# Attention with a two-choice mixture of experts: the expert weights and slot clears asked for step by step, the last chunk's routing stages drawn together, routed weights for two tiles at once

## What was changed

Four parts.

- The gate and the constants are asked for by ScalarE's own queue at step 97; their copies move from step 100 to step 105. The four up parts are split at steps 109, 114, 119 and 124.
- SyncE walks on through attention with a wait for the scores at every step from 97, and asks one by one for the up parts, the clears (steps 106 to 128), the rows (131, 133, 135) and, as the units free the space, for 16 single experts' up weights of 352 KB (five from step 113, six from 129, five from 145) and three parts of the down weights (experts 10 to 12, 13 to 15, 0 to 1). Two parts (experts 2 to 5, 6 to 9) remain after the last score.
- The fourth chunk's stages move: both choices behind item 5's split, the rank product behind down(5), tile counts behind item 6, slots behind item 7, experts behind item 8; row moments and rows stand behind their items' splits instead of ahead.
- Routed weights and places are made for two tiles at a time, and the wait for the store of four tiles back moves from `route` to `take`.

```diff
+    UP_EACH = 5
+    UP_LOAD_AT = tuple(FREE_AT + UP_EACH * q for q in range(4))
+    UP_SPLIT_AT = tuple(FREE_AT + 12 + UP_EACH * q for q in range(4))
+    CLEAR_AT = tuple(FREE_AT + 9 + 2 * i for i in range((SLOTS + RING - 1) // RING))
+    ROWS_AT = tuple(FREE_AT + 34 + 2 * c for c in range(LAST_C))
+
+    EXPERT_UP_AT = tuple(first_step[UNITS - 3] + 1 + 3 * e for e in range(5)) + \
+        tuple(first_step[UNITS - 2] + 1 + 2 * e for e in range(6)) + tuple(first_step[UNITS - 1] + 1 + 2 * e for e in range(5))
...
+            def load_up(q):
+
+                if q:
+                    sp.wait_ge(weights_low, q + 1)
+                sp.dma_start(up_raw, t["s_up"][:, q // 2, q % 2, :]).then_inc(shared_loaded, 16)
...
+            def load_expert_up(e):
+                sp.dma_start(w_up[:, e], t["w_up"][:, e]).then_inc(experts_loaded, 16)
+
+            def load_expert_down(e0, e1):
+                sp.dma_start(w_dn[:, e0:e1], t["w_dn"][:, e0:e1]).then_inc(experts_loaded, 16)
...
+                if FREE_AT <= s < NS:
+                    sp.wait_ge(pe_scores, GH * s)
+                if s in UP_LOAD_AT:
+                    load_up(UP_LOAD_AT.index(s))
+                if s in CLEAR_AT:
+                    clear_slots(CLEAR_AT.index(s))
+                if s in ROWS_AT:
+                    load_rows(ROWS_AT.index(s))
+                if s in EXPERT_UP_AT:
+                    load_expert_up(EXPERT_UP_AT.index(s))
+                if s == first_step[UNITS - 2] + 10:
+                    load_expert_down(10, 13)
+                if s == first_step[UNITS - 2] + 12:
+                    load_expert_down(13, EXPERTS)
+                if s == first_step[UNITS - 1]:
+                    sp.dma_start(dn_raw, t["s_dn"]).then_inc(shared_loaded, 16)
+                if s == first_step[UNITS - 1] + 11:
+                    load_expert_down(0, 2)
+
             sp.wait_ge(weights_low, 6)
             sp.dma_start(x_tok[LAST_C], t["x"][LAST_C * CH:, :].rearrange("(i p) n -> p i n", p=P)).then_inc(tokens_loaded, 16)
             sp.wait_ge(pe_scores, GH * NS)
-            for e in range(0, EXPERTS, 4):
-                sp.dma_start(w_up[:, e:e + 4], t["w_up"][:, e:e + 4]).then_inc(experts_loaded, 16)
-                sp.dma_start(w_dn[:, e:e + 4], t["w_dn"][:, e:e + 4]).then_inc(experts_loaded, 16)
+            load_expert_down(2, 6)
+            load_expert_down(6, 10)
...
-                    if h == 3 and s == FREE_AT + 3:
+                    if h == 3 and s == FREE_AT:
+
+                        act.dma_start(gate_raw, t["gate"]).then_inc(small_loaded, 16)
+                        act.dma_start(consts, t["consts"]).then_inc(small_loaded, 16)
+                    if h == 3 and s == FREE_AT + 8:
                         act.wait_ge(small_loaded, 32)
...
-            after_hide = {0: (last_moments,), 1: (last_rows,), 2: (room_left,), 5: (scale_probs, first_choice), 6: (second_choice,)}
-            after_low = {2: (low_last_rows,), 3: (copy_last_logits,), 4: (last_softmax,), 8: (late_tiles,), 9: (late_slots,), 10: (experts_of,)}
...
+                if n == 5:
+                    scale_probs(1)
+                    first_choice(1)
+                    second_choice(1)
+                if n == 6:
+                    late_tiles()
+                if n == 7:
+                    late_slots()
+                if n == 8:
+                    experts_of()
                 if n % NG == 0 and n:
                     take_shared(n // NG - 1)
...
+            def route(j, n, r, j0):
+
+                at = slice(j0 % (2 * RING), j0 % (2 * RING) + n)
+                rows = xg[:, r:r + n]
+                for k in range(n):
+                    dve.wait_ge(xg_loaded[r + k], loads_of(j + k, j0 + k))
+                for k, op in enumerate((ALU.is_equal, ALU.not_equal)):
+                    nc.vector.tensor_tensor(which[:, at, k], rows[:, :, BEST], expert_f[:, 0, bass.ds(j, n)], op).then_inc(route_step, 1)
+                dve.wait_ge(route_step, 2 * j + 2)
+                nc.vector.tensor_tensor(part_w[:, at], which[:, at], rows[:, :, WEIGHTS:ROW], ALU.mult).then_inc(route_step, 2)
+                nc.vector.scalar_tensor_tensor(out=dest[:, at], in0=which[:, at, 1], scalar=float(S), in1=rows[:, :, TOKEN],
+                                               op0=ALU.mult, op1=ALU.add).then_inc(routed, 2)
+                dve.wait_ge(route_step, 2 * j + 4)
+                nc.vector.tensor_tensor(weight[:, at], part_w[:, at, 0], part_w[:, at, 1], ALU.add).then_inc(routed, 2)
+
+            def take(j, r, j0):
                 if j0 >= RING:
 
                     dve.wait_ge(ys_stored[r], loads_of(j, j0) - 16)
-                dve.wait_ge(xg_loaded[r], loads_of(j, j0))
...
             def slot_tile(j, r, j0):
-                route(j, r, j0)
+                if j0 % 2 == 0:
+                    route(j, min(2, SLOTS - j0), r, j0)
```

More of the change, by code:

```diff
@@ L288, in build_program @@
                                             for n, name in enumerate(("var_eps2", "rstd2", "neg_mean", "shift")))
-        part_w = lay("part_w", late, 34880, [P, RING, TOP_K])
-        weight, second = lay("weight", late, 34888, [P, RING]), lay("second", late, 34896, [P, RING])
-        dest = lay("dest", late, 34904, [P, RING], I32)
+        part_w = lay("part_w", late, 34880, [P, 2 * RING, TOP_K])
+        which = lay("which", late, 34896, [P, 2 * RING, TOP_K])
+        weight = lay("weight", late, 34912, [P, 2 * RING])
+        dest = lay("dest", late, 34920, [P, 2 * RING], I32)
         ident = sb("ident", [P, P])
@@ L440, in loads_of, with pairs_of @@
             return (j - j0) * (16 // RING) + 16 * (j0 // RING + 1)
+        def pairs_of(j, j0, back=0):
+            return 2 * j + (4 - 2 * (j0 % 2) - 2 * back)
         LEAD = RING + 2
@@ L1233, in _ @@
                 up_shared(n)
-                if n in after_up:
-                    after_up[n]()
+                if n == 2:
+                    turn_last_rows()
+                if n == 3:
+                    last_logits()
+                if n == 4:
+                    turn_last_logits()
                 if n == 1:
@@ L1239, in _ @@
                     down_shared(n - 1)
+                if n == 6:
+                    last_ranks()
             def turn_rows(j, r, par, j0):
@@ L1681, in take_shared @@
                                             y_ps[two].rearrange("p (i n) -> p i n", i=2), ALU.add).then_inc(shared_taken, 1)
-            after_hide = {0: (last_moments,), 1: (last_rows,), 2: (room_left,), 5: (scale_probs, first_choice), 6: (second_choice,)}
-            after_low = {2: (low_last_rows,), 3: (copy_last_logits,), 4: (last_softmax,), 8: (late_tiles,), 9: (late_slots,), 10: (experts_of,)}
             for n in range(SHARED):
                 wide_hide(n)
-                for stage in after_hide.get(n, ()):
-                    stage(1) if stage in (scale_probs, first_choice, second_choice) else stage()
+                if n == 3:
+                    room_left()
@@ L1689, in _ @@
                 split_hidden(n)
-                for stage in after_low.get(n, ()):
-                    stage()
+                if n == 0:
+                    last_moments()
+                if n == 1:
+                    last_rows()
+                if n == 2:
+                    low_last_rows()
+                if n == 3:
+                    copy_last_logits()
+                if n == 4:
+                    last_softmax()
+                if n == 5:
+                    scale_probs(1)
+                    first_choice(1)
+                    second_choice(1)
@@ L1697, in route @@
+            def take(j, r, j0):
                 if j0 >= RING:
                     dve.wait_ge(ys_stored[r], loads_of(j, j0) - 16)
-                dve.wait_ge(xg_loaded[r], loads_of(j, j0))
-                own, best_of = expert_f[:, 0, bass.ds(j, 1)], xg[:, r, BEST:BEST + 1]
-                for k, op in enumerate((ALU.is_equal, ALU.not_equal)):
-                    nc.vector.scalar_tensor_tensor(out=part_w[:, r, k:k + 1], in0=best_of, scalar=own,
-                                                   in1=xg[:, r, WEIGHTS + k:WEIGHTS + k + 1], op0=op, op1=ALU.mult)\
-                      .then_inc(route_step, 1)
@@ L1706, in route @@
-                nc.vector.tensor_scalar(second[:, r:r + 1], best_of, own, float(S), ALU.not_equal, ALU.mult)\
-                  .then_inc(route_step, 1)
-                dve.wait_ge(route_step, 3 * j + 3)
-                nc.vector.tensor_tensor(weight[:, r:r + 1], part_w[:, r, 0:1], part_w[:, r, 1:2], ALU.add).then_inc(routed, 1)
-                nc.vector.tensor_tensor(dest[:, r:r + 1], second[:, r:r + 1], xg[:, r, TOKEN:TOKEN + 1], ALU.add)\
-                  .then_inc(routed, 1)
-            def take(j, r, j0):
```

58 lines of the change are left out of this document (22 added, 36 removed).

## The program it belongs to

```python
q = (x @ Wq); c = x @ Wkv_down; k = c @ Wk_up; v = c @ Wv_up      # 16 heads, rope on 12 of 16 values
x = layernorm(x + softmax(mask(q k^T / 4)) v)
weights, indices = top_k(softmax(x @ gate_w.T), 2)
y = sum over e of swiglu(x, w1[e], w3[e], w2[e]) * (weight of e for the token, or 0)
z = swiglu(x, sw1, sw3, sw2)
out = layernorm(x + y + z)
```

## The kernel as it stood

| | us |
|---|---|
| median of 3 runs | 838.95 (837.67 to 840.08) |
| the profiled execution | 838.23, its span 836.5 |
| mean granted TensorE clock in it | 0.931 of full speed |
| TensorE busy | 720.1 (86%) |
| VectorE busy | 577.2 (69%) |
| ScalarE busy | 396.4 (47%) |
| GpSimd busy | 243.6 (29%) |

### Its profile

The page is one execution under the profiler, slowest core; times in us unless marked ns, Lnnn a source line. Parts: engine busy times, 40 slices in busy tenths (PEclk is TensorE's granted clock), DMA queues, the critical chain, the costliest instruction groups (busy, mean ns, idle before and its releaser), DMA issues.

```text
span 836.5 us, 13801 instructions
## 1 busy us (share of the span) xinstructions
PE 720.1 (86%) x4150; PEld 473.3 (57%) x4151; DVE 577.2 (69%) x1402; ACT 396.4 (47%) x848; POOL 243.6 (29%) x321
## 2 busy tenths in 40 slices
PE   4579899999999999999799999999839599999920
PEld 3467675664755666466355565544728466666610
DVE  6745779878789877776688888636616566665645
ACT  3125465555665756576466666668213122222203
POOL 6317172431261043107011010101650323333323
PEclk9659899999999999999899999999979799999965
DMA  4764315250051105001514800002950223333244
GB/s 130 170 158 109 97 40 139 80 130 20 2 128 51 52 1 138 16 1 39 132 43 123 263 2 1 20 2 69 318 207 2 83 77 94 97 95 95 82 170 157
DMA packets 43783, 75.96 MB, mean 91 GB/s; under 512 B 6004, under 2 KB 23668, under 8 KB 42860
## 3 DMA queue, kind: packets, MB, share of 16 engines
q1 hardware_dynamic: 36396, 57.75, 25.3%
q0 software_dynamic: 4896, 13.67, 4.8%
q10 hardware_dynamic: 2432, 3.80, 1.3%
HBM read 41.91 MB, written 32.93 MB: 89 GB/s over the span
## 4 chain that ended last, share of the span: by engine, by line
PE 64%; DVE 12%; issue 9%; DMA 6%; POOL 3%; ACT 3%; SPq 1%; ACTq 1%; another core or an unknown queue 1%; POOLq 0%; DVEq 0%
PE banks_ps L1055 15%; PE banks_ps L1112 14%; PE banks_ps L1092 12%; PE banks_ps L1152 7%; PE banks_ps L1188 5%; DVE mx L1318 4%; PE banks_ps L970 2%; PE banks_ps L1060 2%; PE banks_ps L1247 1%; ACT probs L857 1%; PE banks_ps L1165 1%; DMA q_stack<-kq_split 1%; DVE base L1739 1%; PE banks_ps L1176 1%; DMA token_y<-ys,dest 1%
## 5 line engine op out<-in xcount | busy, mean ns | idle before, releaser
L857 ACT ACTIVATE probs<-banks_ps 128x512 f32<-128x512 f32 (+3 forms) x640 | 302.4, 546 | 189.8 <-PE banks_ps L1092 173.8
L1318 DVE TENSOR_REDUCE mx<-banks_ps 128x1 f32<-128x512 f32 (+3 forms) x576 | 307.8, 593 | 72.4 <-PE banks_ps L1055 71.6
L1055 PE MATMUL banks_ps<-k_stack,q_stack 96*128 96x512 f32 (+3 forms) x832 | 251.2, 366 | 11.2 <-issue 5.6
L1092 PE MATMUL banks_ps<-q_stack,k_stack 98*128 98x512 f32 (+3 forms) x640 | 242.3, 397 | 17.3 <-ACT probs L857 11.4
L1055 PEld LDWEIGHTS banks_ps<-k_stack,q_stack 96*128 96x128 f32 x832 | 151.8, 202 | 89.8 <-issue 34.5
L1092 PEld LDWEIGHTS banks_ps<-q_stack,k_stack 98*128 98x128 f32 x640 | 122.7, 195 | 54.4 <-ACT probs L857 31.5
L1112 PE MATMUL banks_ps<-probs,v_ones 128*17 128x512 f32 (+3 forms) x1280 | 136.6, 543 | 1.1 <-POOL probs L709 0.9
L709 POOL TENSOR_SCALAR_AFFINE_SELECT probs<-probs 128x512 f32<-128x512 f32 x64 | 40.9, 639 | 325.0 <-ACT probs L857 324.8
L767 POOL DMA_INDIRECT token_y<-ys,dest x47 | 45.6, 970 | 96.8 <-DVE ys L1716 53.1
L1152 PE MATMUL banks_ps<-w_up_sb,xg_t 128*128 x188 | 67.9, 484 | 0.3 <-DVE hidden L1650 0.3
L1112 PEld LDWEIGHTS banks_ps<-probs,v_ones 128*17 128x17 f32 x1280 | 29.5, 98 | 67.5 <-issue 36.8
(11 more groups left out here) (182 smaller groups left out, 727.8 us busy)
## 6 DMA issues: line engine op xcount, KB each, us to landing
kq_split<-kq_stage SPq DMA_DIRECT2D x96, 128.0 KB, 2.4
k_stack<-kq_split SPq DMA_DIRECT2D x8, 768.0 KB, 6.2
q_stack<-kq_split SPq DMA_DIRECT2D x32, 192.0 KB, 4.9
xg<-slot_x SPq DMA_DIRECT2D x47, 130.0 KB
slot_x<-blank SPq DMA_DIRECT2D x11, 520.0 KB, 8.6
w_up_sb<-w_up SPq DMA_DIRECT2D x4, 1408.0 KB
w_dn_sb<-w_dn SPq DMA_DIRECT2D x4, 704.0 KB
x_raw<-xT SPq DMA_DIRECT2D x4, 512.0 KB, 6.3
```

Source lines behind the costliest of these rows:

```text
L857: nc.scalar.activation(probs[:, s % PROB_BUFS, h, off:CH], score_bank(n)[:, off:CH], ACT.Exp)\
L1055: ins = nc.tensor.matmul(dst[:, at:at + keys], q_stack[0:STACK, u % 4, h, tile * P:(tile + 1) * P], k_stack[0:STACK, pair, kb * CH + k0:kb ...
L1092: nc.tensor.matmul(score_bank(n)[:, off:CH], k_stack[:, 2 * g + h // 2, b * P:(b + 1) * P], q_stack[:, u % 4, h, off:CH], start=True, stop ...
L1318: last = nc.vector.tensor_reduce(mx[:, u % 2, h * TPC + tile, column:column + 1], bank_of(bank)[:, at:at + keys], AX.X, ALU.max)
```

## Expected

TensorE was taken as busy nearly everywhere, losing time only in attention, the shared network behind it and the first slot tile; -6.9 - 14.9 - 0.4 - 2.3 - 1.6 = -26.1 gave 812.1, 812.8 beside the median, forecast 813, range 802 to 828.

## On the chip

Faster: a run takes 2.4% less time than it did.

The changed kernel takes 818.99 us (median of 4 runs, 814.87 to 820.32), the kernel before 838.53: a ratio of 0.976, 95% interval 0.972 to 0.980. The forecast was 813, range 802 to 828. The total came out near it, but not by its own sum: of the two largest terms one was wrong in its cause, of the other little more than a third reached the total, and a rival put in much of what they left out. The span of the profiled execution is 818.4 us against 836.5.

| stretch | before | after | difference | forecast |
|---|---|---|---|---|
| start to up(0), so all of attention | 583.52 | 581.10 | -2.4 | -6.9 |
| up(0) to up(4) | 20.67 | 20.56 | -0.1 | 0 |
| up(4) to down(5) | 27.46 | 24.16 | -3.3 | -14.9 |
| down(5) to the first slot rows' turn | 33.17 | 31.46 | -1.7 | -0.4 |
| from there to up of slot tile 1 | 5.85 | 3.88 | -2.0 | -2.3 |

A forecast was written before the change was run, and what follows sets the result against it.

The forecast's parts named there:

- The gate, -6.9: In attention, asking for gate and constants earlier on ScalarE's queue removes the wait before the gate copy: -6.9 us, bounds 5.9 and 8.1.
- behind it are only clears: In attention, SyncE's wait before the next up part delays only clears and first expert loads, not needed until later: no cost.
- slower: Rival, chance 0.04: loads in attention hold an engine's code or data, 6.9 us a hold; six holds make +41, 854.
- Expert weights in attention, -14.9: Behind attention, loading most expert weights earlier removes the shared network's stall: -14.9 us, bounds 0 and 14.9.
- code stood behind 8.4 MB of weights: Behind attention, engines ran out of code because its refill queued behind expert weights all requested at attention's end.
- the stall stays: Rival, chance 0.14: the scatter or a memory conflict, not the weights, starves TensorE behind attention; the 14.9 stay, 827.7.
- Stages, -0.4: Fourth chunk's stages moved closer, from up(6) to the first slot tile: -0.4 us, bounds -5.1 and +3.
- first tile, -2.3: The first slot tile starts on a warm TensorE at clock 1.00 instead of 0.59: -2.3 us, bounds 0 and 2.4.
- The three waits: TensorE's waits in the fourth chunk's stages: 1.8 us for the rank product, 3.4 before down(6), 2.3 before down(9).
- speeds up as well: Rival, chance 0.16: the tile loop gains 4.5 to 10.4 us if VectorE's standing for stores slows it; 808.3 to 802.4.
- counts nothing in the loop: In the tile loop, VectorE's saving from two-tile weights and the moved store wait lies beside TensorE's products: 0.
- The tail, -1.6: In the last tile, TensorE no longer waits for a hidden product held by a store: -1.6 us, bounds 0 and 1.6.

The follow-up runs named there:

- e1: The changed kernel with its 22 early row scatters after the first two held on GpSimd until VectorE has split item 7; 830.66 us, ratio 0.989.
- e6: The changed kernel with routing weights worked out tile by tile again, the wait for the stores staying in take; 820.49 us, ratio 0.980.
- e4: The changed kernel with all expert weights asked for after the last score again, in eight transfers; 819.12 us, ratio 0.976.
- e8: The kernel before with one edit: early tile i's scatters wait for 3i/4 (rounded down) finished splits; 828.91 us, ratio 0.988.
- e9: The changed kernel with shared up splits, clears and five expert loads at other steps, early scatters of tiles 4 to 11 behind the fifth to seventh split; 808.30 us, 0.967.
- e2: The changed kernel with each early tile's two scatters waiting for (2i+1)/3 (rounded down) finished splits; 807.82 us, ratio 0.964.

## Review

### Why the prediction was right, and where it was not

**The gate, -6.9: the mechanism right, the local size a little low, and part of it given back.** The stretch around it gained 8.1 us. The step that failed is "behind it are only clears": the prediction saw that SyncE stands in front of the next up part, but took what comes out afterwards as harmless because nobody waits for the clears themselves. They came out beside the store of the unit's maxima, and the split itself stands in front of those maxima on VectorE: 2.8 us in this execution, some 1.2 by the wait (as in e1 and e6) and the rest with the clock that fell behind it. Waits for m_rows were the sign named for the rival "slower", but no expert load is needed for this one (e4)., on which transfers in attention were costed at nothing, lies inside one unit and holds no such boundary. 2.1 us more were the part ahead of step 97, whose code is the same; the last 0.8 was not traced.

**Expert weights in attention, -14.9: size right, cause wrong.** Without the stall the stretch takes 11.75 us (11.73 in two of five kernels), so the stall is 15.7 us in the kernel before and 12.4 in the changed one. The step that failed is the reading that code stood behind 8.4 MB of weights. The rival "the stall stays" was right in its cause, the scatter, and had a chance of 0.14. Its counterargument, scatters beside a busy TensorE in 653 to 658, was a row of a later place where, as e1 shows, fifteen in a row stall nobody. The observation named for it, "issue" gaps at items 3 to 5 with the weights' queue quiet, is in the trace. The Trainium skill ("DMA: Bandwidth & Descriptors", Queues, rings and completion order) has each DMA engine go round its queues packet by packet. TensorE, ScalarE and VectorE ran on beside a busy weights' queue in e8, so nothing here speaks against that rule.

That the stall comes from a run of scatters, and goes with short pauses in it, is shown. What the engines lack meanwhile is not. In the changed kernel no instruction packet is recorded between 596 and 632, and in e9 the first one behind the run starts at 623.98, as ScalarE goes on (623.93); but one passes during the run in the kernel before (600.4), in the changed kernel itself (594.6) and in e1 (629.5).

**Stages, -0.4, and first tile, -2.3: right in kind.** The three waits came where they were put, at 1.97, 3.27 and 1.60 us instead of 1.8, 3.4 and 2.3, with the clock at 0.71 about the second:

```profile
634.94:640.90 5.96, 5.06 (x22) 4.40 (x23) 4.43 (x16) 1.23 (x2) 0.18 (x1) 0.71 0.01 3
```
The prediction charged a lost clock behind two waits; behind the third it stayed at 1.00 (651.58 to 657.28), and that wait was shorter. The stretch gained 1.7 and the first tile 2.0.

**The tile loop, 0 in the forecast: wrong.** The rival "speeds up as well", whose reason was VectorE's standing for stores, was right, at -6.2 between its bounds of -4.5 and -10.4. The step that failed is "counts nothing in the loop": the store's wait was counted only in the last tile, where TensorE's standing was visible. In the loop TensorE was shown busy 117.96 of 122.46 us, and by that it was called bound by TensorE; but the same products are busy for 115.34 us in the changed kernel, at the same clock of 1.00, so 2.6 us of that busy time were not the products' own work. A slip beside it changes nothing in the sum: a pair of tiles had ten small VectorE instructions before, not eight.

**The tail, -1.6.** That wait is gone, and the stretch gained 2.4.

So two misses of about 4.5 and 11.6 us stood against 6.2 and some smaller gains that were not forecast, and 818.99 lies 6 us above 813. That it also lies just inside the 807 to 819 given to the forecast's own mechanism is luck: the mechanism of the largest term was another, and a rival's gain stood in for it.

### What to carry to other kernels

A stall that no semaphore explains is to be tried against every queue that is active in it, the light ones too: hold one back, and see whether the stall goes. Break long runs of indirect DMAs with short waits for landing, no more often than needed (every four here; every two delayed what follows). A wait is placed by what stands behind it on its engine: the same wait for a store cost 6 us in front of the hidden product and nothing two tiles later, and a transfer or a split that costs nothing inside a unit can cost where the next unit's scores wait.

### What was not expected of the hardware

A run of indirect scatters stalled TensorE, ScalarE and VectorE at a DMA share of 0.27 (613 to 617), while transfers at 0.86 in the earlier trace rows stalled nobody. GpSimd issues one every 1.28 us. In three kernels the last of ScalarE's waits ended 0.04 us (e2), 2.5 us (e9) and 2.7 us (changed kernel) after the end of the run's last issue. A pause of 1.7 to 2.5 us, waiting for landing, after every four scatters was enough to prevent it; fifteen in a row beside later items did no harm (e1), while sixteen beside items 5 to 7 did (e9), and what makes the difference stays open.
